# Building dense adjacency blocks from one-hots: fp32 one-hots, two buffers, against bf16 one-hots with the edge weight in three parts and three buffers

## The chip, the cores and the metric

One core of one Trainium2 chip runs the whole program in one launch. The metric is device time in microseconds. The engines are named as the profile does: PE (TensorE, its weight loads apart as PEld), DVE (VectorE), ACT (ScalarE), POOL (GpSimd) and SP (SyncE, here a queue of DMA issues).

## The reference, cut to what matters

A graph with 3125 nodes, 64 features and 53,125 edges, sorted by destination, goes through four residual blocks. The first has three layers in which messages are weighted sums over edges; the third counts edges.

```python
def gin_layer(x, src, dst, ew, w1, b1, w2, b2):
    msg = x[src] * ew[:, None]
    agg = jax.ops.segment_sum(msg, dst, num_segments=x.shape[0])
    h = agg + x
    h = jax.nn.relu(h @ w1 + b1)
    return h @ w2 + b2

x = layernorm(x + L0(x))   # three gin_layers: 64, 128 and 64 hidden features
x = layernorm(x + L1(x))   # two relational layers, 65 edge types
x = layernorm(x + L2(x))   # degree-normalised sum over edges
x = layernorm(x + L3(x))   # relational layer, 8 edge types
```

For the sums of L0 and L2 the kernel needs, for each destination and each source, the sum of the edge weights and the number of edges: two dense matrices, 3125 by 3125.

## The kernel before, in words

**Tiles, units, groups, batches.** Sources are numbered by a block (25 blocks of 125 nodes) and a row within it. Four destinations make a tile; its edges sit on 128 partitions, in two halves of 64 slots, each for two of the four destinations. Four tiles (16 destinations) make a unit, 16 units (256 destinations) a group, 128 tiles (32 units) a batch. There are 782 tiles, 196 units, 13 groups (the last has 4 units) and 7 batches.

**Fields.** For each batch, DVE's `count` finds where its edges begin, POOL gathers their records, DVE's `take` makes a field that names the cell, ACT's `copy_fields` copies the source row and the weight, PE's `turn_fields` transposes the three fields to one column per tile, and ACT's `keep_fields` writes them to `fields`. The cell of an edge is its source block and which of the half's two destinations it goes to: 50 cells. Before, the cell field is 16384 times the block plus the distance to the half's first destination, and an edge of another tile equals no cell.

**One unit.** DVE's `cells(u)` makes one-hots by comparing the fields with patterns: `src_hot` (128 source rows) and `cell_hot` (50 plain cells, then the same 50 times the edge weight), for four tiles at once. PE's `build(u)` multiplies them, for each tile and half, into a PSUM bank of `ring` (two pairs of banks in turn): rows are source rows, columns cells, first counts, then weights. The profile shows each of its fp32 products as two matmul records. ACT's `evict(u)` copies the four pieces to `dense_w` and `dense_c`. When a group is evicted, SP stores both to DRAM.

**Order of the work.** Each engine runs its own written-out list, held together by semaphores. `cells(u)` waits until `build(u - 2)` is done (two buffers of one-hots), `build(u)` until `cells(u)` and `evict(u - 2)` are. The first L0 layer runs along with it: in group g, PE puts slices of four blocks of `agg(g - 1)` behind every second build, and smaller steps (`hidden`, `gin_out`, `turn_out`) of group g - 2 between them. In DVE's list `count(c + 1)` stands behind unit 2 of a batch and `take(c)` behind unit 12; PE's `turn_fields(c)` stands behind build 18, ACT's `keep_fields(c)` behind eviction 20. Behind the stage come the other two layers of L0, which load `dense_w` back group by group, and then the other blocks, much of whose time POOL's gathers set.

Of the kernel before, what the change touches and what calls it, by code (L numbers as in the profile page):

```python
# [36 lines left out]
ALU = mybir.AluOpType  # L37
# [36 lines left out]
def bass_gnn(nc, A, out, scratch):  # L74
# [47 lines left out]
    with ExitStack() as ctx:  # L122
        def sb(name, shape, dt=F32):
            return ctx.enter_context(nc.sbuf_tensor(name, shape, dt))
# [93 lines left out]
        iota_r = sb("iota_r", [128, 128])  # L218
        iota_q = sb("iota_q", [128, NQ])
# [15 lines left out]
        with ExitStack() as early:  # L235
            def under(name, shape, dt=F32):
                return early.enter_context(nc.sbuf_tensor(name, shape, dt))

            src_hot = under("src_hot", [128, 2, UNIT_TILES, 128])
            cell_hot = under("cell_hot", [128, 2, UNIT_TILES, 2 * NQ])  # L240
            fields = under("fields", [128, 3, NBATCH * BATCH])
            rec_k = under("rec_k", [128, 2, 2, 3 * SLOT])
            field_k = under("field_k", [128, 3, 2 * SLOT])
            away = under("away", [128, 3, 2 * SLOT])
# [437 lines left out]
        def _(pool):  # L682
# [7 lines left out]
            pool.iota(iota_r[:, :], pattern=[[1, 128]], base=0, channel_multiplier=0,  # L690
                      allow_small_or_imprecise_dtypes=True).then_inc(sem("pool_made"), 1)
            pool.iota(iota_q[:, :], pattern=[[int(FAR), NQ // 2], [1, 2]], base=0, channel_multiplier=0,
# [83 lines left out]
        def _(act):  # L776
# [39 lines left out]
            def keep_fields(c):  # L816
                act.wait_ge(sem("fields_turned"), c + 1)
                act.activation(fields[:, :, BATCH * c:BATCH * (c + 1)],
                               aux_ps[1][:, 0:3 * BATCH].rearrange("p (f j) -> p f j", f=3), ACT.Copy)\
                   .then_inc(sem("fields_kept"), 1)  # L820
# [370 lines left out]
        def _(pe):  # L1191
# [20 lines left out]
            def turn_fields(c):  # L1212

                pe.wait_ge(sem("recs_taken"), c + 1)
                pe.wait_ge(sem("recs_copied"), c + 1)
                if c:
                    pe.wait_ge(sem("fields_kept"), c)
                for n in range(3):
                    last = pe.transpose(aux_ps[1][:, BATCH * n:BATCH * (n + 1)], field_k[:, n, :], ident[:, :])
                last.then_inc(sem("fields_turned"), 1)  # L1220

            def build(u):

                n = min(UNIT_TILES, TILES - UNIT_TILES * u)
                pe.wait_ge(sem("cells"), u + 1)
                if u == 0:
                    pe.wait_ge(sem("x_fm_done"), XBANKS)
                if u >= 2:
                    pe.wait_ge(sem("evicted"), u - 1)
                for t in range(n):  # L1230
                    for h in range(2):
                        half = slice(SLOT * h, SLOT * (h + 1))
                        last = pe.matmul(ring[u % 2][h][:, 2 * NQ * t:2 * NQ * (t + 1)],  # L1233
                                         src_hot[half, u % 2, t, :], cell_hot[half, u % 2, t, :])
                        if t == n - 1:
                            last.then_inc(sem("built", h), 1)
# [58 lines left out]
            for g in range(NDG):  # L1295
                for i in range(units_of(g)):
# [14 lines left out]
                    if g >= 2 and i == 8:  # L1311
                        turn_out(g - 2)
# [322 lines left out]
        def _(dve):  # L1635
# [44 lines left out]
            def take(c):  # L1680
# [19 lines left out]
                settle()  # L1700
                for h in range(2):
                    for x in range(2):
                        last = dve.tensor_scalar(away[:, x, SLOT * h:SLOT * (h + 1)],
                                                 away[:, 2, SLOT * h:SLOT * (h + 1)], float(x), 0.0,
                                                 ALU.is_equal, ALU.add, accum_out=degree[:, c, h, x:x + 1])
                last.then_inc(sem("degrees_made"), 1)

            def cells(u):

                if u >= 2:  # L1710
                    dve.wait_ge(sem("built", 0), u - 1)
                    dve.wait_ge(sem("built", 1), u - 1)
                if u % 32 == 0:
                    dve.wait_ge(sem("fields_kept"), u // 32 + 1)
# [3 lines left out]
                def each(k, width):  # L1718
                    return fields[:, k, first:first + n].unsqueeze(2).to_broadcast([128, n, width])

                plain = cell_hot[:, u % 2, 0:n, 0:NQ]
                dve.tensor_tensor(plain, iota_q[:, :].unsqueeze(1).to_broadcast([128, n, NQ]), each(1, NQ),  # L1722
                                  ALU.is_equal).then_inc(sem("plain_cells"), 1)
                dve.tensor_tensor(src_hot[:, u % 2, 0:n, :], iota_r[:, :].unsqueeze(1).to_broadcast([128, n, 128]),  # L1724
                                  each(0, 128), ALU.is_equal)
                dve.wait_ge(sem("plain_cells"), u + 1)
                dve.tensor_tensor(cell_hot[:, u % 2, 0:n, NQ:2 * NQ], plain, each(2, NQ), ALU.mult)\  # L1727
# [645 lines left out]
```

## Time and profile before

| | us |
|---|---|
| median of 3 runs | 2619.72 (2618.47 to 2624.19) |
| the profiled execution | 2616.8 |
| its span, first to last instruction | 2615.0 |
| PE busy in it | 1774.9 (68%) |
| DVE busy | 1334.9 (51%) |
| POOL busy | 1206.5 (46%) |
| ACT busy | 545.4 (21%) |

The span is the profiled part of the execution's own time; 1.8 us lie around it. Shares are over the whole span and hide that the stages have different limits; matmuls overlap, so PE's busy time is not a measure of its pace.

### The profile page before, as it was taken

The numbers are of one execution on the slowest core, as the hardware profiler recorded it, in microseconds if no ns is written. First come the engines' busy times: TensorE is split into PE (matmuls) and PEld (weight loads), VectorE is DVE, ScalarE is ACT, GpSimd is POOL, SyncE is SP. The second block draws the span as 40 slices with busy tenths as digits, with TensorE's granted clock in tenths as the row PEclk, the third lists the DMA queues.
The fourth block names the chain that finished last, engine by engine and source line by source line (L and its number), as shares of the span: only waits on it lengthen the run. The fifth ranks groups of instructions, "written<-read, shape, count | busy, mean of one in ns | idle before, by whom it ended". The sixth has DMA issues, their size and how long they took to land.

```text
span 2615.0 us, 32567 instructions
## 1 busy us (share of the span) xinstructions
PE 1774.9 (68%) x10480; PEld 1136.9 (43%) x10480; DVE 1334.9 (51%) x3752; ACT 545.4 (21%) x1672; POOL 1206.5 (46%) x1287
## 2 busy tenths in 40 slices
PE   1888996789896577777764555556578655555554
PEld 1766774455563344444442333333345333333332
DVE  4777774752555455556553455455533233433441
ACT  1555662211442211121120000000012100000000
POOL 1000000000001777777764777777720177777775
PEclk9899998889998788888896777766779766676665
DMA  6444548988699144444444111111126211111111
GB/s 163 174 171 164 211 175 276 393 327 364 225 323 287 38 140 122 122 136 139 122 119 131 27 26 27 26 26 27 26 71 210 89 28 28 28 28 28 28 28 22
DMA packets 128381, 332.96 MB, mean 127 GB/s; under 512 B 75592, under 2 KB 82864, under 8 KB 108093
## 3 DMA queue, kind: packets, MB, share of 16 engines
q1 hardware_dynamic: 84509, 288.72, 31.2%
q0 software_dynamic: 40608, 42.35, 8.2%
q8 instruction: 64, 1.05, 0.2%
q10 hardware_dynamic: 3156, 0.48, 0.1%
q14 instruction: 44, 0.36, 0.0%
HBM read 154.83 MB, written 176.62 MB: 127 GB/s over the span
## 4 chain that ended last, share of the span: by engine, by line
POOL 43%; PE 24%; issue 17%; DVE 8%; DMA 4%; ACTq 1%; SPq 1%; ACT 1%; POOLq 0%; DVEq 0%
POOL msgs L756 43%; PE sum_ps L1254 6%; PE tab_ps L1233 6%; DMA dense_w<-dense_w_d 2%; PE tab_ps L1366 2%; PE sum_ps L1366 1%; PE tab_ps L1482 1%; PE sum_ps L1605 1%; PE tab_ps L1581 1%; ACTq L786 1%; DVE under_mark L1670 1%; PE tab_ps L1583 1%; DVE src_hot L1724 1%; DVE cell_hot L1722 1%; DVE cell_hot L1727 1%
## 5 line engine op out<-in xcount | busy, mean ns | idle before, releaser
L1429 PE MATMUL sum_ps<-hot,msgs 128*64 128x200 f32 x2496 | 730.2, 460 | 502.8 <-DMA msgs<-table_t,rows_now 205.3
L1429 PEld LDWEIGHTS sum_ps<-hot,msgs 128*64 128x64 f32 x2496 | 436.4, 187 | 744.5 <-DMA msgs<-table_t,rows_now 223.6
L756 POOL DMA_INDIRECT msgs<-table_t65a,rows_now x416 | 399.9, 961 | 666.8 <-DMA table_t65a<-table_blk 540.4
L756 POOL DMA_INDIRECT msgs<-table_t,rows_now x416 | 392.7, 944 | 286.1 <-DMA table_t<-table_blk 159.7
L756 POOL DMA_INDIRECT msgs<-table_t65b,rows_now x416 | 392.7, 944 | 158.6 <-issue 125.9
L1983 DVE TENSOR_SCALAR hot<-aux_ps,rel_now,w_now 128x200 f32<-128x200 f32 x832 | 339.9, 474 | 2.7
L1233 PE MATMUL tab_ps<-cell_hot,src_hot 64*128 64x100 f32 x2348 | 222.9, 289 | 40.7 <-DVE cell_hot L1727 40.4
L1233 PEld LDWEIGHTS tab_ps<-cell_hot,src_hot 64*128 64x128 f32 x2348 | 198.2, 198 | 81.3 <-DVE cell_hot L1727 67.3
L1997 DVE TENSOR_TENSOR acc<-acc,sum_ps 64x200 f32 (+1 forms) x78 | 27.5, 353 | 350.7 <-PE sum_ps L1429 344.7
L1254 PE MATMUL sum_ps<-dense_w,x_nm 125*64 125x256 f32 (+1 forms) x1300 | 174.0, 384 | 0.4 <-DVE x_nm L1742 0.4
L1980 DVE TENSOR_SCALAR hot<-aux_ps,rel_now 128x200 f32<-128x200 f32 x416 | 144.9, 416 | 0.9
L726 POOL DMA_INDIRECT rec_k<-records_d,row_idx x14 | 16.7, 1193 | 275.7 <-DVE row_idx L1678 235.7
L1724 DVE TENSOR_TENSOR src_hot<-iota_r,fields 128x512 f32<-128x512 f32 x196 | 133.6, 681 | 0.0
L838 ACT ACTIVATE dense_w<-tab_ps 128x200 f32<-128x200 f32 x294 | 104.3, 355 | 138.1 <-PE tab_ps L1233 136.4
L975 ACT ACTIVATE rows_now<-row 128x16 int32 (+1 forms) x78 | 16.7, 215 | 547.9 <-PE sum_ps L1429 543.9
L2139 DVE COPY table_blk<-tab_ps 125x512 f32<-125x512 f32 x100 | 69.1, 691 | 99.2 <-PE tab_ps L1482 94.4
L1233 PE MATMUL aux_ps<-cell_hot,src_hot 64*128 64x100 f32 x780 | 118.1, 295 | 0.0
L1722 DVE TENSOR_TENSOR cell_hot<-iota_q,fields 128x200 f32<-128x200 f32 x196 | 71.1, 363 | 74.7 <-PE aux_ps L1233 46.1
L1254 PEld LDWEIGHTS sum_ps<-dense_w,x_nm 125*64 125x64 f32 x1300 | 88.7, 139 | 45.8 <-issue 10.9
L1254 PE MATMUL sum_ps<-dense_w,hws_nm 125*64 125x256 f32 (+1 forms) x650 | 88.7, 403 | 26.7 <-DMA dense_w<-dense_w_d 26.7
L838 ACT ACTIVATE dense_c<-tab_ps 128x200 bf16<-128x200 f32 x294 | 103.8, 353 | 0.0
L1233 PEld LDWEIGHTS aux_ps<-cell_hot,src_hot 64*128 64x128 f32 x780 | 101.4, 198 | 0.0
(236 smaller groups left out, 2406.1 us busy)
## 6 DMA issues: line engine op xcount, KB each, us to landing
dense_w<-dense_w_d SPq DMA_DIRECT2D x24, 3200.0 KB, 13.4
dense_w_d<-dense_w SPq DMA_DIRECT2D x12, 3200.0 KB, 10.3
table_t65b<-table_blk SPq DMA_DIRECT2D x25, 924.0 KB
table_t65b<-table_blk SPq DMA_DIRECT2D x25, 896.0 KB
dense_c_d<-dense_c SPq DMA_DIRECT2D x12, 1600.0 KB, 14.4
cnt_in<-dense_c_d SPq DMA_DIRECT2D x12, 1600.0 KB, 7.1
table_t65a<-table_blk SPq DMA_DIRECT2D x13, 924.0 KB
table_t65a<-table_blk SPq DMA_DIRECT2D x13, 896.0 KB
```

The source lines that it names most:

```text
L756: pool.indirect_dma_start(out=msgs[:, u, j, :], out_offset=None, in_=table[:, :], in_offset=bass.IndirectOffsetOnAxis(ap=rows_now[:, u, j: ...
L838: last = act.activation(place, cells[:, :, kind], ACT.Copy)
L1233: last = pe.matmul(ring[u % 2][h][:, 2 * NQ * t:2 * NQ * (t + 1)], src_hot[half, u % 2, t, :], cell_hot[half, u % 2, t, :])
L1254: last = pe.matmul(sum_ps[m % 2][half, 0:real(g)], turned[p][:, a, :], columns(tile, g, BLK)[:, a, 0:real(g)], start=(a < 2), stop=(a >= N ...
L1366: last = pe.matmul(wide_ring[n % 6][0:BLK, 0:w], x_part[b % 2][:, :], w_part[:, o:o + w], start=(k == 0), stop=(k == 2))
L1429: last = pe.matmul(sum_ps[u][0:D, 0:WIN], msgs[:, u, j, :], hot[:, u, j, :], start=(j == 0), stop=(j == TILE - 1))
L1722: dve.tensor_tensor(plain, iota_q[:, :].unsqueeze(1).to_broadcast([128, n, NQ]), each(1, NQ), ALU.is_equal).then_inc(sem("plain_cells"), 1)
L1724: dve.tensor_tensor(src_hot[:, u % 2, 0:n, :], iota_r[:, :].unsqueeze(1).to_broadcast([128, n, 128]), each(0, 128), ALU.is_equal)
L1980: last = dve.tensor_scalar(hot[:, u, j, :], columns, rel_now[:, u, j:j + 1], None, ALU.is_equal)
L1983: last = dve.tensor_scalar(hot[:, u, j, :], columns, rel_now[:, u, j:j + 1], w_now[:, u, j:j + 1], ALU.is_equal, ALU.mult)
L1997: dve.tensor_tensor(at(acc, base, WIN), at(acc, base, WIN), sum_ps[u][0:D, 0:WIN], ALU.add).then_inc(sem("added"), 1)
L2139: dve.tensor_copy(table_blk[0:BLK, o:o + w], tab_ps[c % 3][0:BLK, 0:w])\
```

## The change

- `src_hot`, `cell_hot`, `fields` and both patterns are bf16. The four tiles of a unit are the innermost dimension of one-hots and patterns (they were an outer one), and the patterns are written out for the four tiles.
- There are three buffers of one-hots instead of two.
- The weight of an edge is written as three bf16 parts, whose sum is the weight: `fields` has five rows instead of three, and `split_fields` makes the second and third part on DVE. `cell_hot` has four blocks of 50 cells: plain, and one for each part.
- A product of fp32 becomes three of bf16 for each tile and half: 100 columns (plain and first part), then 50 and 50, added up in the same PSUM columns.
- Cells are numbered 1 to 50, with 0 for an edge of another tile, so that bf16 holds them exactly; `take` makes the number with three more operations.
- `turn_fields` waits for the end of `take` and for the last split, the first `cells` of a batch waits for its split, and `turn_out` waits for a split where it writes the same bank.

```diff
-            src_hot = under("src_hot", [128, 2, UNIT_TILES, 128])
-            cell_hot = under("cell_hot", [128, 2, UNIT_TILES, 2 * NQ])
-            fields = under("fields", [128, 3, NBATCH * BATCH])
+            src_hot = under("src_hot", [128, 3, 128, UNIT_TILES], BF16)
+            cell_hot = under("cell_hot", [128, 3, 4 * NQ, UNIT_TILES], BF16)
+            fields = under("fields", [128, 5, NBATCH * BATCH], BF16)
+            iota_r = under("iota_r", [128, 128, UNIT_TILES], BF16)
+            iota_q = under("iota_q", [128, NQ, UNIT_TILES], BF16)
...
-            pool.iota(iota_r[:, :], pattern=[[1, 128]], base=0, channel_multiplier=0,
+            pool.iota(iota_r[:, :, :], pattern=[[1, 128], [0, UNIT_TILES]], base=0, channel_multiplier=0,
...
-            pool.iota(iota_q[:, :], pattern=[[int(FAR), NQ // 2], [1, 2]], base=0, channel_multiplier=0,
+            pool.iota(iota_q[:, :, :], pattern=[[1, NQ], [0, UNIT_TILES]], base=1, channel_multiplier=0,
...
             def turn_fields(c):
-                pe.wait_ge(sem("recs_taken"), c + 1)
+                pe.wait_ge(sem("degrees_made"), c + 1)
                 pe.wait_ge(sem("recs_copied"), c + 1)
                 if c:
-                    pe.wait_ge(sem("fields_kept"), c)
+                    pe.wait_ge(sem("fields_split"), c)
...
                 for t in range(n):
-                    for h in range(2):
-                        half = slice(SLOT * h, SLOT * (h + 1))
-                        last = pe.matmul(ring[u % 2][h][:, 2 * NQ * t:2 * NQ * (t + 1)],
-                                         src_hot[half, u % 2, t, :], cell_hot[half, u % 2, t, :])
+                    for first, end in ((0, 2), (2, 3), (3, 4)):
+                        for h in range(2):
+                            half = slice(SLOT * h, SLOT * (h + 1))
+                            o = 2 * NQ * t + NQ * (first > 0)
+                            last = pe.matmul(ring[u % 2][h][:, o:o + NQ * (end - first)],
+                                             src_hot[half, u % 3, :, t],
+                                             cell_hot[half, u % 3, NQ * first:NQ * end, t],
+                                             start=(first == 0), stop=(end == 4))
...
                     if g >= 2 and i == 8:
+                        pe.wait_ge(sem("fields_split"), min(NBATCH, (u + 8) // 32 + 1))
                         turn_out(g - 2)
...
             def take(c):
...
+                dve.scalar_tensor_tensor(out=away[:, 1, :], in0=away[:, 1, :], scalar=-2.0 / FAR,
+                                         in1=away[:, 2, :], op0=ALU.mult, op1=ALU.add).then_inc(step(), 1)
...
+                dve.tensor_tensor(away[:, 0, :], away[:, 0, :], field_k[:, 1, :], ALU.add)\
+                   .then_inc(step(), 1)
+                settle()
+                dve.scalar_tensor_tensor(out=field_k[:, 1, :], in0=away[:, 1, :], scalar=1.0,
+                                         in1=away[:, 0, :], op0=ALU.add, op1=ALU.mult)\
+                   .then_inc(sem("degrees_made"), 1)
+
+            def split_fields(c):
+                batch = slice(BATCH * c, BATCH * (c + 1))
+                dve.wait_ge(sem("fields_kept"), c + 1)
+                dve.tensor_tensor(away[:, 0, :], aux_ps[1][:, 2 * BATCH:3 * BATCH], fields[:, 2, batch],
+                                  ALU.subtract).then_inc(step(), 1)
+                settle()
+                dve.tensor_copy(fields[:, 3, batch], away[:, 0, :]).then_inc(step(), 1)
+                settle()
+                dve.tensor_tensor(fields[:, 4, batch], away[:, 0, :], fields[:, 3, batch], ALU.subtract)\
+                   .then_inc(sem("fields_split"), 1)
...
             def cells(u):
-                if u >= 2:
-                    dve.wait_ge(sem("built", 0), u - 1)
-                    dve.wait_ge(sem("built", 1), u - 1)
+                if u >= 3:
+                    dve.wait_ge(sem("built", 0), u - 2)
+                    dve.wait_ge(sem("built", 1), u - 2)
                 if u % 32 == 0:
-                    dve.wait_ge(sem("fields_kept"), u // 32 + 1)
+                    dve.wait_ge(sem("fields_split"), u // 32 + 1)
...
-                plain = cell_hot[:, u % 2, 0:n, 0:NQ]
-                dve.tensor_tensor(plain, iota_q[:, :].unsqueeze(1).to_broadcast([128, n, NQ]), each(1, NQ),
-                                  ALU.is_equal).then_inc(sem("plain_cells"), 1)
-                dve.tensor_tensor(src_hot[:, u % 2, 0:n, :], iota_r[:, :].unsqueeze(1).to_broadcast([128, n, 128]),
-                                  each(0, 128), ALU.is_equal)
+                plain = cell_hot[:, u % 3, 0:NQ, 0:n]
+                dve.tensor_tensor(plain, iota_q[:, :, 0:n], each(1, NQ), ALU.is_equal)\
+                   .then_inc(sem("plain_cells"), 1)
+                dve.tensor_tensor(src_hot[:, u % 3, :, 0:n], iota_r[:, :, 0:n], each(0, 128), ALU.is_equal)
                 dve.wait_ge(sem("plain_cells"), u + 1)
-                dve.tensor_tensor(cell_hot[:, u % 2, 0:n, NQ:2 * NQ], plain, each(2, NQ), ALU.mult)\
+                dve.tensor_tensor(
+                    cell_hot[:, u % 3, NQ:4 * NQ, 0:n].rearrange("p (k q) t -> p k q t", q=NQ),
+                    plain.unsqueeze(1).to_broadcast([128, 3, NQ, n]),
+                    fields[:, 2:5, first:first + n].unsqueeze(2).to_broadcast([128, 3, NQ, n]), ALU.mult)\
                    .then_inc(sem("cells"), 1)
...
             take(0)
+            split_fields(0)
...
                         take(c)
+                    if c < NBATCH and u % 32 == 24:
+                        split_fields(c)
```

## Rows read from the trace of the kernel before

**Rows 1.** PE and the other engines by stretch: busy us (instructions), granted clock, DMA

```profile
53.00:405.00 352.00, 310.89 (x3769) 243.03 (x3769) 275.83 (x722) 213.29 (x835) 12.77 (x10) 0.95 0.47 175
...
850.00:1130.00 280.00, 191.31 (x817) 120.23 (x817) 154.25 (x389) 55.55 (x119) 213.27 (x220) 0.84 0.37 108
```

**Rows 2.** timeline of the first 57 us: start, us, engine, what [idle before]

```profile
0.92 0.56 POOL L683 IOTA dst_h<- 128x512 int32 x1 [0.40 <-POOLq L2358]
...
37.06 0.08 DVE L1703 DVE_READ_ACCUMULATOR away<-away 128x1 f32 x1
...
51.73 0.31 PEld L1219 LDWEIGHTS aux_ps<-ident,field_k 128*128 128x128 f32 x3 [1.32 <-issue]
...
52.91 0.37 DVE L1722 TENSOR_TENSOR cell_hot<-iota_q,fields 128x200 f32<-128x200 f32 x1 [15.77 <-ACT fields L818]
```

**Rows 3.** timeline of SP's queue, 200 to 405 us

```profile
204.19 0.35 SPq L562 DMA_DIRECT2D dense_w_d<-dense_w  x1
...
230.77 0.35 SPq L562 DMA_DIRECT2D dense_w_d<-dense_w  x1
...
264.27 0.35 SPq L562 DMA_DIRECT2D dense_w_d<-dense_w  x1
...
266.10 13.41 SPq L405 DMA_DIRECT2D t_i<-in_edge_type_dram  x1
...
404.18 0.32 SPq L562 DMA_DIRECT2D dense_w_d<-dense_w  x1
```

**Rows 4.** waits between 53 and 405 us: total us, times, longest

```profile
PEld tab_ps L1233 <- DVE cell_hot L1727: 67.3, 99, 5.6
DVE cell_hot L1722 <- PE aux_ps L1233: 46.1, 55, 2.4
```

**Rows 5.** chain that ended last, 53 to 405 us: start, us, what

```profile
96.01 1.01 PE sum_ps L1254 x8
98.98 1.01 PE sum_ps L1254 x8
```

**Rows 6.** timeline of all engines, 96 to 99.2 us

```profile
96.95 0.18 PEld L1233 LDWEIGHTS tab_ps<-cell_hot,src_hot 64*128 64x128 f32 x1 [0.39 <-DVE cell_hot L1727]
...
97.84 0.98 PEld L1233 LDWEIGHTS tab_ps<-cell_hot,src_hot 64*128 64x128 f32 x16
...
98.12 0.35 ACT L838 ACTIVATE dense_w<-tab_ps 128x200 f32<-128x200 f32 x1 [1.02 <-PE tab_ps L1233]
98.23 0.37 DVE L1722 TENSOR_TENSOR cell_hot<-iota_q,fields 128x200 f32<-128x200 f32 x1 [0.58 <-PE aux_ps L1233]
...
99.01 0.39 ACT L838 ACTIVATE dense_w<-tab_ps 128x200 f32<-128x200 f32 x1
```

**Rows 7.** timeline of DVE, around a take and around a count

```profile
76.99 0.41 DVE L1686 TENSOR_SCALAR field_k<-rec_k,below 128x64 f32<-128x64 f32 x2
...
78.85 0.36 DVE L1722 TENSOR_TENSOR cell_hot<-iota_q,fields 128x200 f32<-128x200 f32 x1
79.13 0.68 DVE L1724 TENSOR_TENSOR src_hot<-iota_r,fields 128x512 f32<-128x512 f32 x1
...
80.01 0.36 DVE L1722 TENSOR_TENSOR cell_hot<-iota_q,fields 128x200 f32<-128x200 f32 x1
...
112.59 1.81 DVE L1670 TENSOR_SCALAR_CACHE_REDUCE under_mark<-smp_b,below 128x1536 bf16<-128x1536 f32 x1
...
118.23 0.37 DVE L1722 TENSOR_TENSOR cell_hot<-iota_q,fields 128x200 f32<-128x200 f32 x1
```

**Rows 8.** timeline of PE's weight loads, then of its matmuls, at 2057 us

```profile
2057.72 0.10 PEld L1581 LDWEIGHTS tab_ps<-cnt_in,hws_hi_mid 125*128 125x128 bf16 x1
...
2057.69 0.19 PE L1581 MATMUL tab_ps<-cnt_in,hws_hi_mid 125*128 125x53 bf16 x1
...
2057.87 0.18 PE L1583 MATMUL tab_ps<-cnt_in,hws_lo 125*128 125x53 bf16 x1
```

**Rows 9.** groups of DVE's instructions: xcount, busy us, mean ns, idle before

```profile
L1926 DVE TENSOR_TENSOR x_rest<-post_ps,x_hi_mid 64x125 f32<-64x125 f32 x25 | 7.3, 293 | 2.9 <-ACT x_hi_lo L946 2.1
```

More of the change, by code:

```diff
@@ L216, in bass_gnn @@
         rel_b = sb("rel_b", [D, 1])
-        iota_r = sb("iota_r", [128, 128])
-        iota_q = sb("iota_q", [128, NQ])
         below = sb("below", [128, NBATCH, 3])
@@ L817, in keep_fields @@
                 act.wait_ge(sem("fields_turned"), c + 1)
-                act.activation(fields[:, :, BATCH * c:BATCH * (c + 1)],
+                act.activation(fields[:, 0:3, BATCH * c:BATCH * (c + 1)],
                                aux_ps[1][:, 0:3 * BATCH].rearrange("p (f j) -> p f j", f=3), ACT.Copy)\
@@ L1230, in build @@
                 for t in range(n):
-                    for h in range(2):
-                        half = slice(SLOT * h, SLOT * (h + 1))
-                        last = pe.matmul(ring[u % 2][h][:, 2 * NQ * t:2 * NQ * (t + 1)],
-                                         src_hot[half, u % 2, t, :], cell_hot[half, u % 2, t, :])
-                        if t == n - 1:
-                            last.then_inc(sem("built", h), 1)
+                    for first, end in ((0, 2), (2, 3), (3, 4)):
[6 more added lines that the diff above has]
+                                             start=(first == 0), stop=(end == 4))
+                            if t == n - 1 and end == 4:
+                                last.then_inc(sem("built", h), 1)
             def agg(m, first, end):
@@ L1700, in take @@
                 settle()
+                dve.scalar_tensor_tensor(out=away[:, 1, :], in0=away[:, 1, :], scalar=-2.0 / FAR,
+                                         in1=away[:, 2, :], op0=ALU.mult, op1=ALU.add).then_inc(step(), 1)
                 for h in range(2):
-                    for x in range(2):
-                        last = dve.tensor_scalar(away[:, x, SLOT * h:SLOT * (h + 1)],
+                    for x, tile in ((0, away[:, 0, :]), (1, field_k[:, 1, :])):
+                        last = dve.tensor_scalar(tile[:, SLOT * h:SLOT * (h + 1)],
@@ L1704, in take @@
                                                  away[:, 2, SLOT * h:SLOT * (h + 1)], float(x), 0.0,
                                                  ALU.is_equal, ALU.add, accum_out=degree[:, c, h, x:x + 1])
-                last.then_inc(sem("degrees_made"), 1)
+                last.then_inc(step(), 1)
+                settle()
[5 more added lines that the diff above has]
+                   .then_inc(sem("degrees_made"), 1)
@@ new lines, in split_fields @@
+            def split_fields(c):
[5 more added lines that the diff above has]
+                dve.tensor_copy(fields[:, 3, batch], away[:, 0, :]).then_inc(step(), 1)
+                settle()
+                dve.tensor_tensor(fields[:, 4, batch], away[:, 0, :], fields[:, 3, batch], ALU.subtract)\
+                   .then_inc(sem("fields_split"), 1)
@@ L1718, in each @@
                 def each(k, width):
-                    return fields[:, k, first:first + n].unsqueeze(2).to_broadcast([128, n, width])
-                plain = cell_hot[:, u % 2, 0:n, 0:NQ]
-                dve.tensor_tensor(plain, iota_q[:, :].unsqueeze(1).to_broadcast([128, n, NQ]), each(1, NQ),
-                                  ALU.is_equal).then_inc(sem("plain_cells"), 1)
-                dve.tensor_tensor(src_hot[:, u % 2, 0:n, :], iota_r[:, :].unsqueeze(1).to_broadcast([128, n, 128]),
-                                  each(0, 128), ALU.is_equal)
+                    return fields[:, k, first:first + n].unsqueeze(1).to_broadcast([128, width, n])
+                plain = cell_hot[:, u % 3, 0:NQ, 0:n]
+                dve.tensor_tensor(plain, iota_q[:, :, 0:n], each(1, NQ), ALU.is_equal)\
+                   .then_inc(sem("plain_cells"), 1)
+                dve.tensor_tensor(src_hot[:, u % 3, :, 0:n], iota_r[:, :, 0:n], each(0, 128), ALU.is_equal)
                 dve.wait_ge(sem("plain_cells"), u + 1)
-                dve.tensor_tensor(cell_hot[:, u % 2, 0:n, NQ:2 * NQ], plain, each(2, NQ), ALU.mult)\
+                dve.tensor_tensor(
+                    cell_hot[:, u % 3, NQ:4 * NQ, 0:n].rearrange("p (k q) t -> p k q t", q=NQ),
+                    plain.unsqueeze(1).to_broadcast([128, 3, NQ, n]),
+                    fields[:, 2:5, first:first + n].unsqueeze(2).to_broadcast([128, 3, NQ, n]), ALU.mult)\
                    .then_inc(sem("cells"), 1)
```

## The prediction, made before the changed kernel was run

> **What bounds the kernel now.** I first placed the changed code in time. The table of stretches [rows 1] gives TensorE (PE) 311 of 352 us of work between 53 and 405 us, VectorE (DVE) 276, ScalarE (ACT) 213; everything the diff touches runs there or just ahead of it. The timeline of the start and of SP's queue fix the edges: the first one-hot is written at 52.91 us [rows 2], and the last group of the dense matrices is handed to its store at 404.18 [rows 3]. The stage is thus 351 us for 196 units of four tiles, 1.79 us a unit. Whatever follows (reloads of the dense matrices, then gathers) waits for these stores, so an earlier end of the stage moves all the rest, and no later line is edited. A group of 16 units takes 26.6 us (204.19 to 230.77) and 33.5 where a count lies in it (230.77 to 264.27) [rows 3].
>
> The waits of the stage [rows 4] show a loop with no single owner: PE's weight loads wait 67 us for DVE's one-hots, and DVE waits 46 us for PE to release a buffer. The chain shows the rhythm of most of a group: two builds and one slice of aggregation of 1.01 us, the slice starting at 96.01 and again at 98.98, so 2.97 us for two units [rows 5]. Inside it [rows 6]:
> - PE starts a build at 96.95 and the next at 97.84: 0.89 us for 16 matmul records, two halves at a time, 110 ns a pair. Two builds and the slice are 2.79 of the 2.97.
> - ACT evicts a unit in 0.89 us when it doesn't wait (98.12 to 99.01).
> - DVE sits idle 0.58 us before 98.23 until PE has released one of the two buffers.
>
> DVE needs 1.16 us a unit if nothing holds it (78.85 to 80.01), and a count keeps it for 5.64 us (112.59 to 118.23) [rows 7]. So PE is the bound in the twelve units of a group that carry whole slices, and the handover between DVE and PE elsewhere.
>
> **The change, part by part.** *One-hots on DVE.* The operations stay three: 200, 512 and now 600 elements (it was 200) with all operands bf16 and four adjacent elements innermost. By the rows [rows 7] 912 elements take 1.16 us from start to start, and 312 more elements make an operation 0.32 us longer (0.36 and 0.68): 1.03 ns an element, which leaves 0.07 to 0.08 fixed in each, so 0.28 for 200 elements and 0.605 for 512. No row has an all-bf16 operation of this kind, so the ends are: no faster per element, 0.28 + 0.605 + 0.70 = 1.58 us a unit; twice as fast, 0.18 + 0.34 + 0.385 = 0.90. I take 0.90, since every operand has its elements side by side and half the bytes. The Trainium skill (VectorE: DVE Perf Modes, The perf-mode tier table) has such operations at twice the fp32 rate in SBUF. No run here shows it yet; the other end is a rival below.
>
> *Builds on PE.* Per tile and half, two fp32 passes of 100 columns become three bf16 matmuls of 100, 50 and 50 columns, each with its own weight load: 24 records a unit for 16. The nearest rows are bf16 matmuls of 53 columns that each load 128 columns of weights: eight of them start between 2057.69 and 2057.87, 25.5 ns apart [rows 8]. At the same pace per column 100 columns take 45 ns. If halves overlap fully, as the pairs do now, a unit is 4 x (45 + 25.5 + 25.5) = 0.38 us; if they run one behind the other, 8 x 96 = 0.76. I take 24 x 25.5 = 0.61, records going out no faster than seen and the wide one hidden under its partner. The weights and moving columns are now read with a step of four elements; no row shows that, and the far end (as slow as now per record) is the rival that ends on the other side.
>
> *Third buffer.* DVE may run three units ahead, so the 0.58 us hold [rows 6] goes where DVE is faster than PE.
>
> *What is late next.* With builds of 0.61, two units and a slice are 2 x 0.61 + 1.01 = 2.23 us, and with 0.10 of the 0.18 that now lie between them (2.97 less 2.79) 2.33. DVE needs 1.80 for them, ACT 1.79. The two PSUM banks give a loop of their own: build 0.61, 0.29 until its eviction starts (97.84 + 0.89 to 99.01), about 1.04 of eviction with its tail, 0.10 back, 2.04 for two units. So PE stays the bound there, 2.97 becomes 2.33. Six such pairs a group save 3.8 us. The other four units save their build time, 4 x 0.28 = 1.1.
>
> *More work on DVE per batch (two groups).* Taking a batch gains three operations, the split into parts is three more. The nearest row is a 125-column subtraction from PSUM at 293 ns [rows 9], 0.33 with the wait behind it: 2.0 us a batch, 1.0 a group. DVE has 0.53 us to spare in each of six pairs; without that cover all of it would count. Between 0 and 1.0 I take 0.4. Queued behind these waits are the next one-hots, and behind them PE, with three units in hand.
>
> *Waits that move.* PE's transposes of the fields now wait for the end of the longer take. For the first batch the take ends at 37.06 and the transposes start at 51.73 [rows 2]: 14 us of cover for 1 us. Later ones lie six units behind it in the loop. The first split stands bare between the kept fields and the first one-hot at 52.91: +0.9 us. The wait ahead of turning the outputs can hold PE at every second such point until the split is done, 0 to 0.9 us five times; it is in the 0.4. The two larger patterns on POOL cost some 0.5 us together by the 512-element one at 0.92 us (0.56) [rows 2], before any input has landed: nothing.
>
> *Counts.* Each still stops DVE 5.64 us; with one more unit in hand PE starves up to 0.9 us less, five times: 0 to 4 us, I take 2.
>
> *Sum.* (3.8 + 1.1 - 0.4) x 12.25 groups = 55; plus 2, less 0.9: 56 to 57 us. Against the profiled execution, 2616.8 us (2615.0 span and 1.8 around it), that is 2560. The median of the runs shown, 2619.7, lies 2.9 (0.1%) above that execution, inside what I leave.
>
> **Ends of the forecast.** Builds of 0.76: pair 2.63, saving 0.34 x 6 + 4 x 0.13 - 0.4 = 2.2 a group, 27 us: 2590. Builds of 0.38: pair 1.87, but then PE (1.87), the banks (1.81), DVE and ACT (1.8) are level, and slices in PE's queue stand ahead of builds whose bank is free; of the 1.10 x 6 + 4 x 0.51 = 8.6 I count on 7 at most, 86 us: 2530.
>
> **Rivals.**
> 1. *DVE gets no faster per element.* For: no row shows the fast form. Against: the elements are adjacent and half as wide. DVE then sets the stage: 196 x 1.58 = 310, five counts 23 (three of 5.64, two over fewer columns), six takes of 1.9 us now (76.99 to 78.85 [rows 7]) with the 2.0 added 23, some 20 small operations of 0.35 us 7, both edges 5, or 368, against 351, with some 4 of waits: 2637, slower. It decides from about 1.4 us a unit.
> 2. *PE is paced by the number of records, strided loads included.* Now 16 records take 0.89, 55 ns each; 24 would take 1.32. For: the strided weights, more loads. Against: 25.5 ns seen with contiguous ones [rows 8]. Pair 2 x 1.32 + 1.01 + 0.1 = 3.75, +4.7 a group, in the seven groups without a count; in the others PE's idle time takes it up: +33, 2650, slower. A record must stay under 37 ns for the build not to grow. The Trainium skill (TensorE: Matmul & The Clock Gate, Back-to-back issue gap) puts a sustained stream of load and matmul at about 81 ns each for 128 columns, which would be 1.94 us a unit and later still. The trace disagrees already: 55 ns for fp32 pairs, 25.5 for bf16.
> 3. *PE's clock falls.* The granted clock is 0.95 in the stage, with PE busy 88% of the time, and 0.84 between 850 and 1130 us, with PE busy 68% [rows 1]. With less to do PE may be granted less. A group holds 16 x 0.61 + 6.25 x 1.01 = 16 us of PE work; at 0.84 that grows by 0.95 / 0.84, 2.1 us, 26 in all: 2586. Against: the slices stay as they are and come closer together.
> 4. *The banks or the stores take it back.* Behind a group's stores an edge load keeps SP's queue 13.4 us from 266.10 on [rows 3], 15.2 after the store's issue; at 22 us a group it fits. If it didn't, no change: 2615.
>
> **How the numbers follow.** Forecast, 2560 with its own range 2530 to 2590: 0.74. Clock: 0.08. DVE: 0.07. Records: 0.07. Nothing: 0.04. The range 2530 to 2600 leaves out the two slower rivals, the empty one and part of the clock's. Less than 0.2% (5 us) can't be told from no change here. Faster 0.82, same 0.04, slower 0.14.
>
> **What would show it.** The two equality one-hots at about 0.26 and 0.42 us long (0.36 and 0.68 now) and the product at 0.47; starts of one unit 0.9 us apart. Builds of 24 records in 0.4 to 0.75 us. Slices 2.3 us apart. DVE's waits for a release short, PE's waits for one-hots left mainly behind counts. Groups of about 22 us, 29 with a count; the first one-hot near 53.8, the last store near 347. It is wrong if one-hots last as long per element as now, if records stand more than 37 ns apart, if the clock in the stage is under 0.85, or if time after the stage changes.

## The result: 25 us faster, less than half of the forecast

The changed kernel takes 2594.93 us (median of 4, 2592.76 to 2597.46) against 2619.9 beside it (2618.47 to 2624.19): a ratio of 0.990 [0.9885, 0.9919]. The forecast was 2560, some 57 us faster; the measured time lies inside its range (2530 to 2600), but with less than half of that gain. The profiled execution took 2592.85 us (span 2591.0), 24 less than that of before.

The gain comes from the stage that the forecast named. SP's queue (start, duration of the issue, what), where [rows 3] has 204.19, 230.77, 264.27 and 404.18:

```profile
190.39 0.35 SPq L562 DMA_DIRECT2D dense_w_d<-dense_w  x1
...
216.77 0.35 SPq L562 DMA_DIRECT2D dense_w_d<-dense_w  x1
...
245.06 0.35 SPq L562 DMA_DIRECT2D dense_w_d<-dense_w  x1
...
377.15 0.32 SPq L562 DMA_DIRECT2D dense_w_d<-dense_w  x1
```

The last store is issued 27.0 us earlier, at 377.15; the forecast had it near 347. The rest of the program moves along and gives back 3 us. A group without a count takes 26.4 us here (26.6 before), one with a count 28.3 (33.5); forecast were 22 and 29. Over all of the queue's stores, the three groups with a long count became 4.2 us shorter on average, the eight others of 16 units 1.0, where 4.5 was worked out for either; the first store comes 5.3 us earlier, and the last group of 4 units is 0.7 us shorter.

VectorE (DVE) does what was forecast. Its timeline at the start of the stage, beside [rows 2, 7]:

```profile
53.48 0.29 DVE L1726 TENSOR_TENSOR away<-aux_ps,fields 128x128 f32<-128x128 f32 x1 [15.04 <-ACT fields L818]
...
54.46 0.26 DVE L1748 TENSOR_TENSOR cell_hot<-iota_q,fields 128x200 bf16<-128x200 bf16 x1
54.64 0.42 DVE L1750 TENSOR_TENSOR src_hot<-iota_r,fields 128x512 bf16<-128x512 bf16 x1
54.98 0.47 DVE L1752 TENSOR_TENSOR cell_hot<-cell_hot,fields 128x600 bf16<-128x600 bf16 x1
55.36 0.26 DVE L1748 TENSOR_TENSOR cell_hot<-iota_q,fields 128x200 bf16<-128x200 bf16 x1
```

0.26, 0.42 and 0.47 us, a unit every 0.90. The split takes 0.98 us ahead of the first one-hot.

TensorE (PE) doesn't. One tile of a build, then the first matmuls of the next, with the clock granted in full:

```profile
128.05 0.26 PE L1235 MATMUL tab_ps<-cell_hot,src_hot 64*128 64x100 bf16 x1
128.05 0.26 PE L1235 MATMUL aux_ps<-cell_hot,src_hot 64*128 64x100 bf16 x1
128.13 0.23 PE L1235 MATMUL tab_ps<-cell_hot,src_hot 64*128 64x50 bf16 x1
128.13 0.23 PE L1235 MATMUL aux_ps<-cell_hot,src_hot 64*128 64x50 bf16 x1
128.18 0.23 PE L1235 MATMUL tab_ps<-cell_hot,src_hot 64*128 64x50 bf16 x1
128.19 0.23 PE L1235 MATMUL aux_ps<-cell_hot,src_hot 64*128 64x50 bf16 x1
128.23 0.28 PE L1235 MATMUL tab_ps<-cell_hot,src_hot 64*128 64x100 bf16 x1
```

Both halves start together, so they overlap, yet the next tile of 200 columns starts 0.18 to 0.19 us later: 0.95 ns a column, where the adjacent columns of [rows 8] took 0.48. A build lasts 0.72 us from its first start to its last, 0.76 with the last matmul, and it does so at either clock: a median of 0.720 in 139 builds at 2.4 GHz, 0.716 in 44 at 1.2 GHz.

The chain of the stage, beside [rows 5] (start, us, what):

```profile
82.59 1.90 PE sum_ps L1258 x8
87.19 1.01 PE sum_ps L1258 x8
89.86 1.01 PE sum_ps L1258 x8
92.52 1.01 PE sum_ps L1258 x8
```

Slices (eight matmuls of the aggregation) are now 2.66 us apart where nothing disturbs them (2.97 before, 2.33 forecast), and some last 1.90 us: those ran at half clock. The stretch, beside [rows 1]:

```profile
53.00:382.00 329.00, 285.89 (x5369) 208.37 (x5371) 228.23 (x761) 212.42 (x837) 10.03 (x10) 0.84 0.51 191
```

The granted clock fell from 0.95 to 0.84 while PE's busy share hardly changed (88% before, 87% now). From first start to last, a slice takes 1.34 us at half clock and 0.705 at full; 12 slices ran wholly at half and 6 partly, against 2 and 1 before, which is 8 us of PE time more.

The builds moved the other way. In the kernel before they did slow down with the clock; two of them behind the count at 112.59 (start, us, what):

```profile
121.35 1.93 PE L1233 MATMUL tab_ps<-cell_hot,src_hot 64*128 64x100 f32 x16
...
127.27 1.14 PE L1233 MATMUL tab_ps<-cell_hot,src_hot 64*128 64x100 f32 x16
```

The first ran at half clock, the second at full. Over the stage before, 19 builds ran wholly or partly at half clock, at up to 1.62 us from first to last start against 0.87, 10.3 us more in all: 11 of them in the first 36 us of the stage, the other eight behind long counts. The changed builds don't slow down, so these 10 us are won back.

The waits, beside [rows 4] (us, times, longest):

```profile
DVE cell_hot L1748 <- PE aux_ps L1235: 38.7, 27, 3.4
PE tab_ps L1235 <- DVE cell_hot L1752: 33.3, 35, 5.7
DVE hws_nm L1770 <- PE aux_ps L1287: 30.1, 10, 3.8
...
PE tab_ps L1235 <- issue: 3.0, 3, 1.7
```

DVE still waits for PE: 38.7 us for the release of a one-hot buffer (46.1 before), 30.1 us where `keep_nodes` copies the node rows that PE's `turn_out` transposes (`hws_nm`, 9.1 before), and 16.5 us for finished slices (a line not shown here). PE also waits 3 us for nothing that the profile names ("issue"), which it did not do before.

### The profile page after: what moved, and what is told of

It reads as the page before. It is cut to its first block, busy times and chain, and to the rows that moved or that the text cites. A ratio compares the mean times of both kernels' runs of the same rounds, so it can differ in the third digit from the quotient of the medians.

```text
span 2591.0 us, 35737 instructions
## 1 busy us (share of the span) xinstructions
PE 1741.1 (67%) x12044; PEld 1097.9 (42%) x12044; DVE 1286.8 (50%) x3794; ACT 542.8 (21%) x1672; POOL 1205.8 (47%) x1287
## 3 DMA queue, kind: packets, MB, share of 16 engines
q8 instruction: 76, 1.25, 0.2%
## 4 chain that ended last, share of the span: by engine, by line
POOL 43%; PE 22%; issue 17%; DVE 8%; DMA 5%; ACT 1%; ACTq 1%; SPq 1%; POOLq 0%; DVEq 0%
POOL msgs L756 43%; PE sum_ps L1258 7%; PE tab_ps L1235 4%; DMA dense_w<-dense_w_d 2%; PE tab_ps L1371 1%; DMA table_t65a<-table_blk 1%; PE sum_ps L1371 1%; PE sum_ps L1610 1%; PE tab_ps L1487 1%; ACTq L786 1%; PE tab_ps L1586 1%; DVE cell_hot L1752 1%; PE tab_ps L1588 1%; DVE under_mark L1675 1%; SPq L617 1%
## 5 line engine op out<-in xcount | busy, mean ns | idle before, releaser
L1235 PE MATMUL tab_ps<-cell_hot,src_hot 64*128 64x50 bf16 (+1 forms) x3522 | 176.6, 241 | 42.1 <-DVE cell_hot L1752 33.3
L1235 PEld LDWEIGHTS tab_ps<-cell_hot,src_hot 64*128 64x128 bf16 x3522 | 155.2, 117 | 83.7 <-DVE cell_hot L1752 57.9
L1258 PE MATMUL sum_ps<-dense_w,x_nm 125*64 125x256 f32 (+1 forms) x1300 | 185.8, 405 | 0.4 <-DVE x_nm L1770 0.4
L1518 PE MATMUL post_ps<-in_blk,root 64*64 64x125 f32 x100 | 24.7, 335 | 108.9 <-DVE in_blk L2174 108.9
L1066 ACT ACTIVATE table_blk<-tab_ps 125x512 f32<-125x512 f32 (+1 forms) x125 | 65.2, 522 | 155.6 <-PE tab_ps L1487 149.7
L1235 PE MATMUL aux_ps<-cell_hot,src_hot 64*128 64x50 bf16 (+1 forms) x1170 | 92.4, 240 | 0.0
L1752 DVE TENSOR_TENSOR cell_hot<-cell_hot,fields 128x600 bf16<-128x600 bf16 x196 | 90.9, 464 | 0.0
```

Of the source, the lines that this page charges most:

```text
L1066: act.activation(table_blk[0:BLK, o:o + w], tab_ps[c % 3][0:BLK, 0:w], ACT.Copy)\
L1235: last = pe.matmul(ring[u % 2][h][:, o:o + NQ * (end - first)], src_hot[half, u % 3, :, t], cell_hot[half, u % 3, NQ * first:NQ * end, t], ...
L1258: last = pe.matmul(sum_ps[m % 2][half, 0:real(g)], turned[p][:, a, :], columns(tile, g, BLK)[:, a, 0:real(g)], start=(a < 2), stop=(a >= N ...
L1752: dve.tensor_tensor(cell_hot[:, u % 3, NQ:4 * NQ, 0:n].rearrange("p (k q) t -> p k q t", q=NQ), plain.unsqueeze(1).to_broadcast([128, 3, N ...
```

## The experiments

The theory (T1) was that the moving operand, read four elements (8 bytes) apart, streams at half rate. Rivals: the weights' step sets the pace (T3), or each matmul has a price (T4). Kernel 3 below is that of experiment 3, and so on. The times are medians of four runs, or of a single run where no interval is given; a ratio in brackets is to the kernel before, run beside it; "last store" is the row of SP's queue that reads 404.18 before and 377.15 after, which is free of what varies later in the program.

**1. Moving columns adjacent again.**

```diff
-cell_hot = under("cell_hot", [128, 3, 4 * NQ, UNIT_TILES], BF16)
+cell_hot = under("cell_hot", [128, 3, UNIT_TILES, 4 * NQ], BF16)
-    cell_hot[half, u % 3, NQ * first:NQ * end, t],
+    cell_hot[half, u % 3, t, NQ * first:NQ * end],
```

> The tiles of cell_hot lie whole again (columns of one tile adjacent), so TensorE's moving operand is read without a step, while src_hot keeps the four tiles innermost. T1 (the moving operand read four elements apart streams at half the rate): the first-to-last start of a build falls from 0.72 us to 0.31 to 0.61 (24 x 25.5 ns is the upper end, from the bf16 matmuls of 53 columns of the kernel before). T3 (the weights read four elements apart set the pace) and T4 (a fixed price of each matmul, 24 x about 31 ns): it stays at 0.72. VectorE now writes cell_hot a tile apart: both one-hot products lose their doubled rate, a unit goes from 0.90 to about 1.3 us, so the time itself is 2600 to 2640 under any of them.

A build at full clock, the first matmul of its first three tiles:

```profile
405.12 0.23 PE L1235 MATMUL tab_ps<-cell_hot,src_hot 64*128 64x100 bf16 x1
...
405.25 0.21 PE L1235 MATMUL tab_ps<-cell_hot,src_hot 64*128 64x100 bf16 x1
...
405.36 0.21 PE L1235 MATMUL tab_ps<-cell_hot,src_hot 64*128 64x100 bf16 x1
```

Builds at full clock take 0.436 to 0.441 us from first to last start (6 of them), at half clock 0.64 (135; so do the others, ahead of 271 us, where this trace has no record of the clock): T1 as expected. The whole took 3075.73 us (1.172 [1.169, 1.176]), far beyond what any theory had, and the reason is DVE (groups of 65 to 345 us: xcount, busy us, mean ns, idle before):

```profile
L1752 DVE TENSOR_TENSOR cell_hot<-cell_hot,fields 128x600 bf16<-128x600 bf16 x67 | 187.0, 2791 | 0.0
L1748 DVE TENSOR_TENSOR cell_hot<-iota_q,fields 128x200 bf16<-128x200 bf16 x67 | 84.5, 1261 | 0.3 <-issue 0.3
```

Writing 600 bf16 elements each 400 bytes from the last, from plain cells that lie as far apart, takes 2.79 us, 4.7 ns an element, six times the adjacent 465 ns. I had allowed for the lost doubling only.

**2. Weights adjacent again** (`src_hot` as `[128, 3, UNIT_TILES, 128]`, the rest as changed).

> The tiles of src_hot lie whole again, so the weights that TensorE loads are adjacent; cell_hot keeps four tiles innermost. T3 (weights read four elements apart set the pace; their loads took 117 ns against 98 for adjacent ones in the kernel before): the build falls from 0.72 us to 0.61 or less. T1 and T4: it stays at 0.72, only the load's own time falls. VectorE's 512-element one-hot goes from 0.42 to 0.55 to 0.75 us, the unit from 0.90 to about 1.15; pairs of builds and a slice (2.66 us) still cover two units, so the time is 2595 to 2615.

Builds take 0.684 us at either clock: the weights' step is worth 0.035 us and T3 falls. The time is 2881.79 us (1.098 [1.094, 1.102]), and the 2595 to 2615 expected was missed for the same reason, DVE's writes far apart (256 bytes here):

```profile
L1750 DVE TENSOR_TENSOR src_hot<-iota_r,fields 128x512 bf16<-128x512 bf16 x89 | 217.0, 2438 | 0.0
```

**3. Two tiles innermost.**

```diff
+src_hot = under("src_hot", [128, 3, UNIT_TILES // 2, 128, 2], BF16)
+cell_hot = under("cell_hot", [128, 3, UNIT_TILES // 2, 4 * NQ, 2], BF16)
-    src_hot[half, u % 3, :, t], cell_hot[half, u % 3, NQ * first:NQ * end, t]
+    src_hot[half, u % 3, t // 2, :, t % 2], cell_hot[half, u % 3, t // 2, NQ * first:NQ * end, t % 2]
```

> Two tiles innermost instead of four: both operands of the build are read two elements apart (4 bytes), and VectorE still writes adjacent pairs; the product goes in two instructions. If the step sets the rate and 4 bytes are free (T1 with a threshold): a build takes 0.31 to 0.61 us, the unit of VectorE 0.9 to 1.0, and the time is 2550 to 2575. If every step costs (T1 without one): 0.72, 2595. T4: 0.72, 2595. If VectorE loses its doubled rate on pairs: unit 1.3 to 1.6, 2620 to 2670.

The timeline of a build at full clock:

```profile
193.32 0.22 PE L1235 MATMUL tab_ps<-cell_hot,src_hot 64*128 64x100 bf16 x1
...
193.38 0.18 PE L1235 MATMUL tab_ps<-cell_hot,src_hot 64*128 64x50 bf16 x1
...
193.43 0.20 PE L1235 MATMUL tab_ps<-cell_hot,src_hot 64*128 64x100 bf16 x1
```

A tile takes 0.10 us instead of 0.18, a build 0.387, and 0.633 at half clock: with 4 bytes between columns the granted clock matters, which it didn't with 8. The same 24 matmuls take half the time, so T4 falls too. DVE's unit is 0.96 us. But the time is 2587.05 (0.986 [0.983, 0.989]) and not the 2550 to 2575 expected. The time after the stage is 8 us longer than the changed kernel's in the profiled executions, and the last store is at 365.21, only 11.9 us ahead of the changed kernel's, for 0.33 us less in each of 196 builds at full clock (0.09 at half). The waits of PE from 53 to 365 us:

```profile
PE tab_ps L1235 <- DVE cell_hot L1758: 56.4, 51, 5.6
PE tab_ps L1235 <- issue: 15.1, 12, 2.7
```

**4. Two buffers instead of three** (all `u % 3` become `u % 2`, the waits one unit nearer).

> The changed kernel with two buffers of one-hots instead of three. VectorE may then begin unit u only once build u-2 is done. If the third buffer bought little, since VectorE loses its lead anyway once a group where it waits for turn_out: 2595 to 2605. If the lead is what carries TensorE over the counts (stalls of 4.1, 3.1 and 2.2 us against 4.6, 4.6 and 3.8 before): 2605 to 2625.

2601.39 us (0.992 [0.989, 0.995]); the last store at 378.89 against 377.15. The intervals overlap, and the two executions differ by 2 us at the last store: the third buffer bought little, the first of the two readings.

**5. Only the first of the three parts in the build.**

```diff
-for first, end in ((0, 2), (2, 3), (3, 4)):
+for first, end in ((0, 2),):
```

> The changed kernel with the second and third part of the weight left out of the build (VectorE still makes them): 8 matmuls of 100 columns a unit instead of 24, so the dense weights are those of the first bf16 part alone. If columns read four elements apart set the pace (0.95 ns each): about 0.33 us from first to last start of a build, at either clock. If each matmul has a fixed price of 31 ns: 0.22. The unit of VectorE stays 0.90, and this is the prediction's low end for the build (0.38): if the rest of its sum is right, the stage saves about 85 us and the time is 2530 to 2545; if the fallen clock and the waits between the engines take the rest, 2555 to 2575.

```profile
145.23 0.26 PE L1235 MATMUL tab_ps<-cell_hot,src_hot 64*128 64x100 bf16 x1
...
145.31 0.27 PE L1235 MATMUL tab_ps<-cell_hot,src_hot 64*128 64x100 bf16 x1
...
145.40 0.27 PE L1235 MATMUL tab_ps<-cell_hot,src_hot 64*128 64x100 bf16 x1
```

A matmul of 100 columns every 0.09 us, 0.27 us from first to last of the four pairs at either clock: the price goes by the column (three spacings of 100 columns at 0.95 ns are 0.285; my 0.33 was too long). The time is 2554.94 us, at the edge of the slower reading, the last store at 334.46, 69.7 us ahead of before. With the build at the 0.37 us that the forecast's far end had, its sum gave 86: some 16 us of it aren't there even so. 17 slices ran wholly at half clock, which is 11 us of PE time.

**6. Pairs with one product** (the fields lie unit by unit, so that product, parts and pairs go in one instruction).

```diff
+cell_hot = under("cell_hot", [128, 3, 4, UNIT_TILES // 2, NQ, 2], BF16)
+fields = under("fields", [128, NBATCH * BATCH // 4, 5, 4], BF16)
+    cell_hot[:, u % 3, 1:4, 0:m, :, :], plain over 3 parts, fields[:, u, 2:5, 0:n] over NQ
```

> Two tiles innermost, and the three parts, the two pairs and the 50 cells in one product of VectorE (the fields lie unit by unit for it), so its unit is 0.90 again and not the 0.96 of the kernel with pairs and two products; the build takes 0.39 us at the full clock and 0.63 at half. If VectorE's unit sets the stage there: 8 to 11 us off the 2587 of the kernel with two products, 2574 to 2581. If TensorE's waits for its own instructions (18.9 us in the stage with pairs, 3.8 in the changed kernel, none before) and the half clock set it: 2583 to 2590.

The unit is 0.89 us, and yet 2585.92 us (0.986 [0.984, 0.988]), last store 362.53: the second reading. A DVE faster by 0.07 us a unit changes nothing that can be told from kernel 3, and PE's waits on "issue" are still 15.6 us.

**7. The changed kernel with keep_nodes after unit 12** instead of 9.

> The changed kernel with one edit: VectorE takes turned node rows (keep_nodes) after unit 12 of a group instead of unit 9, so that it keeps its lead over TensorE, which turns them behind unit 8. VectorE waited 40 us there in the stage. If TensorE is the bound and VectorE's wait costs only the 0.7 us that TensorE then waits in each group: 2587 to 2593. If the lost lead sets the pace of the rest of the group: 2575 to 2587. If the lead is used up by the next wait anyway: 2593 to 2597.

2599.64 us in a single run, last store 372.67. The time lies above every range expected. The wait for turn_out is gone, but the wait for a buffer behind it grew from 38.7 to 60.4 us: the lead is used up by the next wait. The stage ended 4.5 us earlier than the changed kernel's, the program after it took 11 us longer in that execution: whether anything is gained stays open.

**8. Both: pairs with one product, keep_nodes after unit 12.**

> Both edits together: two tiles innermost with one product, and keep_nodes after unit 12. TensorE now has slack (0.39 us of a build against 0.90 of VectorE), so VectorE's waits are on the path: 2570 to 2580 if each wait for turn_out there cost what the trace shows (about 1 us in a group); the same as the kernel with one product alone if TensorE's instruction waits and the counts take it back.

2573.28 us (0.980 [0.977, 0.982]), as expected: it beats the changed kernel (0.990 [0.9885, 0.9919]) and kernel 6 (0.986 [0.984, 0.988]). Last store 353.27. What is left in PE's waits:

```profile
PE tab_ps L1235 <- DVE cell_hot L1760: 45.7, 54, 5.8
PE tab_ps L1235 <- issue: 24.0, 14, 2.6
...
PE sum_ps L1258 <- issue: 3.6, 2, 3.0
```

The longest of the last kind, in PE's timeline, and the DMA queues of the kernel from 145.6 to 147.0 us:

```profile
144.55 0.65 PE L1258 MATMUL sum_ps<-dense_w,x_nm 125*64 125x256 f32 x3
148.19 0.43 PE L1258 MATMUL sum_ps<-dense_w,x_nm 125*64 125x256 f32 x2 [3.00 <-issue]
```

```profile
q8 instruction: 1, 0.02, 4.2%
```

PE stops in the middle of a slice, and a 16 KB piece of instructions is fetched meanwhile. Of the 15 such gaps of over 0.5 us in this stage (30.7 us from start to start) each ends 1.25 to 1.62 us after a transfer of that queue has ended; that the fetch is their cause is read from this timing. The changed kernel has three (3.8 us), the kernel before none. The page counts 64 such transfers before and 76 after: 24 matmuls and 24 weight loads a unit instead of 16 and 16.

**9. Kernel 8 with two parts of the weight** (the last eight bits of it are left out).

```diff
-for first, end in ((0, 2), (2, 3), (3, 4)):
+for first, end in ((0, 2), (2, 3)):
```

> Two tiles innermost, one product, keep_nodes after unit 12, and only two bf16 parts of the weight in product and build (the third part, the last eight bits, is left out): 16 matmuls a unit, so 32 instructions of TensorE a unit as in the kernel before, against 48. If TensorE's waits for its own instructions come from the number of them: these waits fall from 30.7 us in the stage to under 5, the unit of VectorE to about 0.78, and the time to 2540 to 2555. If they come from how fast TensorE gets through the builds, whatever their number: 15 us or more of them stay, 2560 to 2570.

2541.43 us (0.970 [0.967, 0.972]), the last store at 315.19:

```profile
PE tab_ps L1235 <- DVE cell_hot L1760: 35.2, 42, 5.9
PE tab_ps L1235 <- ACT dense_c L838: 14.6, 34, 1.0
PE tab_ps L1235 <- issue: 2.7, 2, 2.3
```

Builds are shorter still (0.285 us at full clock), and with 32 instructions a unit the gaps fall from 30.7 to 4.4 us, while a build goes through its matmuls at nearly the same pace (18 ns each, 16 in kernel 8). The number alone doesn't set them: the changed kernel has the 48 instructions a unit of kernel 8 and 3.8 us of gaps, with builds of 0.72 us. The stage ends 38 us before that of kernel 8, and the gaps alone shrink by 26; but builds are 0.1 us shorter too, and so is DVE's unit (0.79), so what each is worth isn't separated.

**10. A step of 12 bytes** (the changed kernel with two buffers, `cell_hot` as `[128, 2, 4 * NQ, 6]`, four of six places used).

> The changed kernel with two buffers and four tiles of six places innermost, of which four are used: TensorE reads its moving columns 12 bytes apart instead of 8. VectorE's rows of four stay. If the price of a column grows with the bytes that it steps over (0.95 ns for 8 bytes): 1.4 ns, a build of about 1.05 us from first to last start, pairs of units and a slice of 3.3 us, 2650 to 2680. If a step past some size costs one fixed price: the build stays at 0.72, 2595 to 2605.

```profile
128.97 0.30 PE L1235 MATMUL tab_ps<-cell_hot,src_hot 64*128 64x100 bf16 x1
...
129.09 0.25 PE L1235 MATMUL tab_ps<-cell_hot,src_hot 64*128 64x50 bf16 x1
...
129.24 0.32 PE L1235 MATMUL tab_ps<-cell_hot,src_hot 64*128 64x100 bf16 x1
```

0.27 us a tile, 1.37 ns a column, builds of 1.05 us at either clock, 2666.59 us: the price grows with the bytes stepped over.

**11 and 12. A filler for the clock**: one matmul of 112 fp32 columns a unit, which nobody reads, in kernels 5 and 8.

```diff
 if u >= 2:
     pe.wait_ge(sem("evicted"), u - 1)
+    pe.matmul(ring[u % 2][0][0:D, 400:512], x_nm[:, 0, :], ident[0:BLK, 0:112])
 pe.wait_ge(sem("cells"), u + 1)
```

> The changed kernel with only the first part of the weight in the build, and one more matmul a unit that nobody reads: 112 fp32 columns into free columns of the ring's bank, ahead of the wait for the one-hots, in time that TensorE idles in (0.37 us of a build against 0.90 of VectorE's unit). It asks what the half clock costs. Without it that kernel's slices took 1.34 us in 16 of 68 cases and 0.705 in 48, 85 us of the stage at half clock. If the idle TensorE is what lowers the clock: nearly all slices at 0.705, 10 us or more off the stage, 2540 to 2550. If the clock falls all the same: 2555 to 2565, the filler paid for.

> The kernel with two tiles innermost, one product and keep_nodes after unit 12, with the same filler matmul of 112 fp32 columns a unit in TensorE's idle time. If the clock is kept up by it: builds 0.39 and slices 0.705 throughout instead of 0.63 and 1.34 in a quarter of the stage, some 10 us off the stage, 2560 to 2568. If TensorE's waits for its instructions (30.7 us, and two more instructions a unit now) are what the stage waits for: no gain, 2573 to 2580.

The time is 2580.83 us on kernel 5 (last store 334.46 to 357.23), 2584.0 on kernel 8 (353.27 to 357.40). The granted clock of the stage rose, 0.83 to 0.88 (from 84 us on, where both traces have records of it) and 0.86 to 0.93, and the slices wholly at half clock went from 17 to 10 and from 11 to 4. But both kernels got slower, beyond every range expected. From the third build on, 0.19 us of filler 194 times is 37 us of PE time; 23 and 4 us of it show. On kernel 8 the filler also brought the gaps down, from 30.7 us to 7.5, although it adds four instructions a unit:

```profile
PE tab_ps L1236 <- issue: 4.1, 5, 1.3
```

That is 23 us which hide most of the filler's price there, and a second sign that the number of instructions alone doesn't set the gaps. So PE's time is on the path even where PE is idle for a quarter of the stage (211 of 281 us busy in kernel 5), and the filler costs more than the clock returns. What the clock alone costs this stage isn't separated by these two.

## Why the prediction missed

- **DVE, 1.16 to 0.90 us a unit**: right. Rival 1 fell.
- **The build, 0.89 to 0.61**: this is the step that failed. Its pace was taken from matmuls that read adjacent columns, while the step of four elements was named, found in no row, and left to a rival about records. Measured, it is 0.95 ns a column times 800 columns, 0.76 us. Kernels 1, 3 and 10 show the cause, from first to last start of a build: 0.44 us without a step, 0.39 with 4 bytes, 0.72 with 8, 1.05 with 12, while DVE's writes stay adjacent in the last three. What else they change is small: kernel 3 also brings the weights to 4 bytes (taking their step away altogether is worth 0.035 us, by kernel 2), and kernel 10 has two buffers, which leave the build at 0.72 in kernel 4. The guess on how halves overlap was wrong as well: they do overlap, and with kernel 3's layout the build comes out near the 0.38 of the far end.
- **The sum**: with 0.76 its own other end was 27 us and 2590, and the stage ends 27.0 us earlier. That agreement is luck: it holds in the total only. By that end each group would have gained 2.2 us; the groups without a long count gained 1.0, those with one 4.2. Three terms that the sum leaves out lie beside it: 8 us lost in slices at half clock, 3 us lost in instruction waits, and the 10 us won back in builds, some of which the kernel before ran at half clock, at its start and behind counts. What each is worth in stage time isn't separated. Nor would the forecast build have made the forecast time by itself: kernel 3, with builds of 0.39 us, gains 39.0 us at the last store, not 56, with 18.9 us of instruction waits beside it.
- **Counts**: PE's stall behind the first long one stayed (5.7 and 5.9 us), behind the other three it went from 4.6, 4.6 and 3.8 us to 4.1, 3.1 and 2.2. The forecast 2 us are 3.4. The third buffer is not what did it, by kernel 4, and DVE's waits for a release, forecast short, are still 38.7 us, the longest 3.4.
- **Rival 2 (records)**: fell as put, kernel 5 against kernel 3. A count of instructions does matter, by another road: not 55 ns each (kernel 3 has 24 in 0.39 us, 16 each, and so far from the 81 weighed there, too), but in stalls around the fetch of 16 KB of them, 3.8 us in the changed kernel and up to 30.7 once builds are short. No rival had that.
- **Rival 3 (clock)**: happened, 0.84 instead of 0.95, but not at the price of 26 us that it was given, with all of PE's work slower in proportion: it cost 8 us of PE time in slices and nothing in builds, which the step keeps at one pace.
- **Rival 4, and the time after the stage**: the edge loads fit. The time after the last store was to stay, and is 3 us longer than in the profiled execution of before; in the other kernels 4 to 14. That was not pursued.
- **Start**: first one-hot at 54.46, forecast 53.8; the inputs of the stage came 0.6 us later, the split was 0.98 for 0.9.

What stays open is why 16 us of the far end are missing with builds of 0.37 us (kernel 5). Its slices at half clock are 11 us of PE time, but the filler didn't show that they are 11 us of the stage. DVE's wait for `turn_out`, which no forecast held, is 23.2 us there; taking 28.7 us of it out of kernel 6 (kernel 8) ended that stage 9.3 us earlier, but kernel 5 was not run without it.

## What to carry to other kernels

A layout that gives the writer adjacent elements can give TensorE a step: put the step in bytes beside the pace of the nearest matmul before using that pace, and choose the smallest group that keeps the writer fast (two bf16 here, not four). When a change splits one matmul into several, count instructions as well as columns, since a build that becomes short can come to wait for its own code. And if the stage still gets shorter with every unit's work taken off PE, PE is on the path, whatever its busy share says.

## What the runs showed of the hardware

- A bf16 moving operand, two halves of 64 rows at once, cost about 0.5 ns a column with 4 bytes between columns at 2.4 GHz (0.84 at 1.2 GHz), 0.95 with 8 and 1.37 with 12, the last two independent of the clock: 8.4 and 8.8 bytes stepped over in a nanosecond. The Trainium skill (Advanced Engine Details and Errata, Memory Cachelines) speaks of 16-byte lines of SBUF that need at least two hits to hide the access; a step of 8 bytes has two hits and is already at half the rate here, so the measurement decides.
- VectorE wrote bf16 elements that lie 256 or 400 bytes apart at 4.7 to 6.3 ns each (2438 ns for 512, 2791 for 600, 1261 for 200; the 600 are read from elements that lie as far apart), against 0.8 ns in the 600-element product in rows of two or four.
- PE's instructions come in pieces of 16 KB, and PE stood still for up to 3.0 us in the middle of a row of matmuls, each of 15 gaps in kernel 8 ending 1.25 to 1.62 us after such a transfer. By the Trainium skill (Advanced Engine Details and Errata, ISA Cache) such a piece holds 256 instructions. The trace agrees: 16 more in each of 196 units are 12.3 pieces, and the page of after counts 12 more transfers.
